# A fused attention and expert kernel: residual added by VectorE, gates spread by transfers, far rows of two heads sent inside SBUF

### Which function is being tuned?

```python
mod = (silu(c) @ wmod).reshape(8, 6, 1, -1)
sa, ca, ga, sb, cb, gb = (mod[:, i] for i in range(6))
ga = (2 * (ga >= 0) - 1) * jnp.maximum(jnp.abs(ga), 0.25)     # gb likewise
h = layernorm(x) * (1 + ca) + sa
q, k, v = h @ Wq, h @ Wk, h @ Wv                              # 16 heads of 64
weights = softmax(q @ k.T + rel_emb[bucket(key - query)])     # no scaling
x = x + ga * ((weights @ v) @ Wo)
h = layernorm(x) * (1 + cb) + sb
top = argmax(softmax(h @ gate_w.T))                           # one of 2 experts
masked = h * one_hot(top)
routed = sum_e(relu(masked @ w1[e] + b1[e]) @ w2[e] + b2[e])
x = x + gb * (routed + relu(h @ sw1 + sb1) @ sw2 + sb2)
```

### What was edited?

- x is no longer put in PSUM by an identity product. The first output product starts the accumulation, and VectorE adds x afterwards (`add_rows`); statistics, normalisation and the feed-forward products wait for that sum.
- The sum of x and the gated second bias, VectorE's work before, goes to GpSimd (`keep_rows`) and into a new tile `y`, which is stored.
- The gates are written to DRAM and read back into all partitions; the diagonals, the ones product and the copy out of PSUM are gone.
- The gate arithmetic has two drains instead of four, and the product with the second bias moved to GpSimd (`b2_row`).
- The far rows of heads 0 and 1 go from SBUF to SBUF; those of the other 14 heads go through DRAM as before, but later.
- Many calls trade places in the written order of every engine: on ScalarE the exponentials of the bias row and two weight copies stand ahead of the first high parts; on TensorE `project_rest(0, 0)` stands ahead of the first rough scores, and `late_modulation` no longer waits for the first maxima; in the loop over pairs one or two neighbours are exchanged on each engine; at the end `token_product(0, 1)` to `(6, 1)` come earlier, `keep_rows` and the two halves of the output addition come later.

Core of the diff:

```diff
-        gate_diag = sb("gate_diag", [P, 3 * P])
         gate_rows = sb("gate_rows", [P, 3 * P])
-        gates = sb("gates", [P, 6])
-        b2_sum = sb("b2_sum", [P, 2])
-        b2g = sb("b2g", [P, 1])
+        gates = sb("gates", [P, 8])
+        y = sb("y", [P, S])
...
         @block.sync
+            def far_rows_in(h):
+                o = cols_b(h // 2, h % 2)
+                sp.dma_start(op_b[FAR_ROW:B_ROWS, o:o + S], far_stage[h * FAR_ROWS:(h + 1) * FAR_ROWS, :]).then_inc(far_first[h], 16)
+
             sp.wait_ge(qkv_hi, nth(0, 1))
             spread_a_hi(0, 0, first_spread)
             sp.wait_ge(far_step, 7)
-            sp.dma_start(far_scratch, far_stage[:, :]).then_inc(far_out, 16)
+            far_rows_in(0)
             sp.wait_ge(bias_row, 1)
             sp.dma_start(bias_scratch, eb_row[:, :]).then_inc(bias_out, 16)
-            spread_a_hi(0, 1, spread_a[0])
             sp.wait_ge(*lo_part_done(0, 0))
             spread_a_lo(0, 0, first_spread)
+            spread_a_hi(0, 1, spread_a[0])
-            sp.wait_ge(far_out, 16)
-            sp.dma_start(op_b[FAR_ROW:B_ROWS, :].rearrange("p (s c) -> p s c", c=2 * S)[:, :, 0:S],
-                         far_scratch.rearrange("(s p) c -> p s c", p=FAR_ROWS)).then_inc(far_in, 16)
...
+            far_rows_in(1)
             max_rows_in(0)
+            sp.dma_start(far_scratch, far_stage[:, :]).then_inc(far_out, 16)
             spread(1)
+            sp.wait_ge(far_out, 16)
+            sp.dma_start(op_b[FAR_ROW:B_ROWS, 4 * S:].rearrange("p (s c) -> p s c", c=2 * S)[:, :, 0:S],
+                         far_scratch[2 * FAR_ROWS:P, :].rearrange("(s p) c -> p s c", p=FAR_ROWS)).then_inc(far_in, 16)
+            sp.wait_ge(gates_ready, 1)
+            sp.dma_start(gate_scratch.rearrange("k p -> p k"), gates[:, 0:3]).then_inc(gates_out, 16)
             load_pair(4)
             for it in range(PAIRS):
                 if it < LAST:
                     biases_in(sp, it + 1)
                 if it + 5 < PAIRS:
                     load_pair(it + 5)
+                if it == 0:
+                    sp.wait_ge(gates_out, 16)
+                    sp.dma_start(gate_rows[:, :], gate_scratch.rearrange("k p -> (k p)").unsqueeze(0).to_broadcast([P, 3 * P])
+                                 ).then_inc(rows_in, 16)
...
         @block.gpsimd
+            def b2_row():
+
+                pool.wait_ge(rows_in, 16)
+                pool.tensor_tensor(gate_rows[:, 2 * P:3 * P], gate_rows[:, 2 * P:3 * P], gate_rows[:, P:2 * P],
+                                   ALU.mult).then_inc(b2_ready, 1)
+
+            def keep_rows(half):
+
+                pool.wait_ge(x_sum, half + 1)
+                pool.wait_ge(b2_ready, 1)
+                pool.tensor_tensor(y[:, HALVES[half]].rearrange("p (t c) -> p t c", c=P),
+                                   x[:, HALVES[half]].rearrange("p (t c) -> p t c", c=P),
+                                   gate_row(2, 2), ALU.add).then_inc(x_kept, 1)
...
-            ffn_weights_lo(4)
             ffn_gated(5)
+            gate_weights_lo()
             lo_unit(0)
...
+            ffn_weights_lo(4)
             inverse_std(1, 0)
+            b2_row()
+            keep_rows(0)
             ffn_weights_lo(5)
+            keep_rows(1)
             inverse_std(1, 1)
...
         @block.scalar
-            def gate_diagonals():
-                act.wait_ge(gates_ready, 1)
-                for k, scale in enumerate((gates[:, 0:1], gates[:, 1:2], b2g[:, 0:1])):
-                    mm = act.activation(gate_diag[:, k * P:k * P + P], ident, ACT.Copy, scale=scale)
-                mm.then_inc(diag_done, 1)
-
-            def gate_rows_out():
-                act.wait_ge(spread_gate, 1)
-                act.activation(gate_rows[:, :], TURN[:, 0:3 * P], ACT.Copy).then_inc(rows_done, 1)
...
-            pair_hi_part(0, 0)
-            pair_hi_part(0, 1)
             act.wait_ge(rel_mm, 1)
             act.activation(eb_row[:, :], BIAS_BANK[0:H, 0:OFFS], ACT.Exp).then_inc(bias_row, 1)
             qk_weights_hi(1)
+            pair_hi_part(0, 0)
+            pair_hi_part(0, 1)
+            qk_weights_hi(2)
             lo_part(0, 0)
...
         @block.vector
-                raw, size, sign = mod[:, 2:6:3], gates[:, 2:4], gates[:, 4:6]
+                raw, above, below = mod[:, 2:6:3], gates[:, 3:5], gates[:, 5:7]
                 dve.wait_ge(mod_out, 1)
-                dve.tensor_scalar(size, raw, -1.0, None, ALU.mult)
-                dve.tensor_scalar(sign, raw, 0.0, 2.0, ALU.is_ge, ALU.mult)
+                dve.tensor_scalar(above, raw, 0.25, None, ALU.max)
+                dve.tensor_scalar(below, raw, -0.25, None, ALU.min)
                 dve.tensor_scalar(mod[:, 4:5], mod[:, 4:5], 1.0, None, ALU.add)
-                dve.tensor_tensor(b2_sum[:, 0:1], b2T[:, 0:1], b2T[:, 1:2], ALU.add)
+                dve.tensor_tensor(gates[:, 7:8], b2T[:, 0:1], b2T[:, 1:2], ALU.add)
                 dve.drain()
-                dve.tensor_tensor(size, size, raw, ALU.max)
-                dve.tensor_scalar(sign, sign, -1.0, None, ALU.add)
-                dve.tensor_tensor(b2_sum[:, 1:2], b2_sum[:, 0:1], b2T[:, 2:3], ALU.add)
+                dve.scalar_tensor_tensor(above, raw, 0.0, above, ALU.is_ge, ALU.mult)
+                dve.scalar_tensor_tensor(below, raw, 0.0, below, ALU.is_lt, ALU.mult)
+                dve.tensor_tensor(gates[:, 2:3], gates[:, 7:8], b2T[:, 2:3], ALU.add)
                 dve.drain()
-                dve.tensor_scalar(size, size, 0.25, None, ALU.max)
-                dve.drain()
-                dve.tensor_tensor(gates[:, 0:2], size, sign, ALU.mult)
-                dve.drain()
-                dve.tensor_tensor(b2g[:, :], gates[:, 1:2], b2_sum[:, 1:2], ALU.mult).then_inc(gates_ready, 1)
+                dve.tensor_tensor(gates[:, 0:2], above, below, ALU.add).then_inc(gates_ready, 1)
...
-            def keep_rows(half):
-                dve.tensor_tensor(x[:, HALVES[half]].rearrange("p (t c) -> p t c", c=P),
-                                  RESID_BANKS[half][:, HALVES[half]].rearrange("p (t c) -> p t c", c=P),
-                                  gate_row(2, 2), ALU.add).then_inc(x_kept, 1)
+            def add_rows(half):
+
+                dve.wait_ge(resid, half + 1)
+                dve.tensor_tensor(x[:, HALVES[half]], x[:, HALVES[half]], RESID_BANKS[half][:, HALVES[half]],
+                                  ALU.add).then_inc(x_sum, 1)
 
             def rows_out(half):
 
                 dve.wait_ge(down_done, CHUNKS * (half + 1))
                 dve.wait_ge(x_kept, half + 1)
-                dve.tensor_tensor(x[:, HALVES[half]], x[:, HALVES[half]], RESID_BANKS[half][:, HALVES[half]],
+                dve.tensor_tensor(y[:, HALVES[half]], y[:, HALVES[half]], RESID_BANKS[half][:, HALVES[half]],
...
+            tops(1, 0)
             gates_from_mod()
-            tops(1, 0)
             band(0, 0, 0)
...
         @block.tensor
-            def keep_x(half):
-
-                if half == 0:
-                    pe.wait_ge(*projection_read(LAST, 2))
-                else:
-                    pe.wait_ge(top_done, 8 * PAIRS)
-                pe.matmul(RESID_BANKS[half][:, HALVES[half]], ident, x[:, HALVES[half]], start=True, stop=False)
-
-            def spread_the_gates():
-
-                pe.wait_ge(diag_done, 1)
-                pe.wait_ge(mrow_done, 2)
-                pe.matmul(TURN[:, 0:3 * P], ones[:, :], gate_diag[:, :], start=True, stop=True).then_inc(spread_gate, 1)
...
             def token_product(n, half):
+                if n == 0 and half == 0:
+                    pe.wait_ge(*projection_read(LAST, 2))
+                if n == 0 and half == 1:
+                    pe.wait_ge(top_done, 8 * PAIRS)
                 o = n * PAIR_COLS + WO
                 for t in (2 * half, 2 * half + 1):
                     mm = pe.matmul(RESID_BANKS[half][:, t * P:t * P + P], ctxT[:, n * S + t * P:n * S + t * P + P],
-                                   w_raw[:, o:o + P], start=False, stop=n == LAST and t % 2 == 1)
+                                   w_raw[:, o:o + P], start=n == t % 2 == 0, stop=n == LAST and t % 2 == 1)
...
             def down(i):
-                    pe.wait_ge(x_kept, half + 1)
-                    pe.wait_ge(ln[1]["xn"], 2 * half + 2)
+                    pe.wait_ge(x_sum, half + 1)
...
             keep_warm(bank[2], WARM_HEAD[4])
-
-            for t in range(TPB):
-                first_rough_scores(0, t)
-            pe.wait_ge(ln[0]["lo"], 2)
             pe.wait_ge(minus_filled, 1)
             project_rest(0, 0)
+            first_rough_scores(0, 0)
+            first_rough_scores(0, 1)
+            first_rough_scores(0, 2)
+            first_rough_scores(0, 3)
+            project_rest(0, 1)
             first_rough_scores(1, 0)
-            project_rest(0, 1)
+            first_rough_scores(1, 1)
+            project(1, 0)
             pe.wait_ge(top_done, TPB)
```

(208 more changed lines are left out.)

101 lines of the change are left out of this document (43 added, 58 removed).

### Where does the old version spend its time?

How to read it: one execution, slowest core, us unless ns; L and a number is a source line. 1 busy time by engine, 2 the same in 40 slices (tenths; PEclk the granted TensorE clock), 3 DMA queues, 4 the chain that set the end, 5 groups by cost and what they waited for, 6 DMA issues and landing times.

```text
span 134.7 us, 4023 instructions; the slowest of 8 cores (134.0 to 134.7 us)
## 1 busy us (share of the span) xinstructions
PE 126.9 (94%) x1506; PEld 84.2 (63%) x1507; DVE 111.3 (83%) x258; ACT 80.7 (60%) x223; POOL 90.3 (67%) x110
## 2 busy tenths in 40 slices
PE   6998986979999999999999999999999999999991
PEld 2353342437367466665765756658879996999990
DVE  0767978999899999999999999978654696999861
ACT  4226367395759559578786476783846712777450
POOL 1236115669599979999999999999999954020000
PEclk9999999999999999999999999999999999999999
DMA  3995679980785792495288399298020000000011
GB/s 96 220 171 167 157 154 231 215 150 34 156 173 107 172 242 98 101 210 125 60 181 161 85 198 170 49 204 186 18 78 5 0 5 0 0 5 2 5 39 39
DMA packets 11523, 15.06 MB, mean 112 GB/s; under 512 B 1456, under 2 KB 7632, under 8 KB 11504
## 3 DMA queue, kind: packets, MB, share of 16 engines
q1 hardware_dynamic: 11216, 14.57, 49.2%
q10 hardware_dynamic: 288, 0.23, 0.6%
HBM read 8.06 MB, written 0.43 MB: 63 GB/s over the span
## 4 chain that ended last, share of the span: by engine, by line
PE 55%; POOL 25%; DVE 9%; issue 6%; ACT 3%; DVEq 0%; ACTq 0%
POOL probs_lo L562 19%; PE twin L1256 5%; PE twin L1385 4%; PE twin L1507 4%; PE twin L1396 3%; PE twin L1365 3%; DVE row_max L1008 3%; PE twin L1421 3%; PE twin L1423 2%; PE twin L1422 2%; PE twin L1548 2%; PE twin L1553 2%; PE twin L1569 2%; PE twin L1568 2%; PE twin L1567 2%
## 5 line engine op out<-in xcount | busy, mean ns | idle before, releaser
L562 POOL TENSOR_TENSOR probs_lo<-probs 128x512 f16<-128x512 f32 x56 | 56.7, 1044 | 4.5 <-DVE probs L1018 4.3
L1008 DVE TENSOR_REDUCE row_max<-twin 128x2 f32<-128x1024 f32 x28 | 34.2, 1221 | 0.3 <-PE twin L1365 0.2
L705 ACT ACTIVATE probs<-twin 128x294 f32<-128x294 f32 (+1 forms) x56 | 20.1, 360 | 10.2 <-PE twin L1396 9.8
L1018 DVE TENSOR_TENSOR probs<-twin,exp_bias 128x218 f32<-128x218 f32 (+1 forms) x56 | 23.6, 440 | 2.6 <-ACT twin L707 2.3
L707 ACT ACTIVATE twin<-twin 128x218 f32<-128x218 f32 (+1 forms) x56 | 22.9, 409 | 0.0
L1421 PEld LDWEIGHTS twin<-v_hi,probs 128*128 128x128 bf16 x224 | 20.4, 97 | 2.5 <-POOL probs_lo L562 1.4
L1421 PE MATMUL twin<-v_hi,probs 128*128 128x65 f16 x224 | 21.8, 194 | 0.2 <-POOL probs_lo L562 0.2
L1422 PE MATMUL twin<-v_lo,probs 128*128 128x64 f16 x224 | 21.7, 193 | 0.0
L1423 PE MATMUL twin<-v_hi,probs_lo 128*128 128x65 f16 x224 | 21.7, 193 | 0.0
L1385 PE MATMUL twin<-op_a 128*128 128x512 f16 x56 | 21.4, 383 | 0.2 <-DMA op_b<-parts 0.2
L1396 PE MATMUL twin<-op_b 73*128 73x512 f16 x56 | 21.3, 380 | 0.0
(11 more groups left out here) (165 smaller groups left out, 309.3 us busy)
## 6 DMA issues: line engine op xcount, KB each, us to landing
op_a<-parts SPq DMA_DIRECT2D x32, 128.0 KB, 2.5
w_raw<-in_w SPq DMA_DIRECT2D x13, 256.0 KB, 4.3
exp_bias<-bias_scratch SPq DMA_DIRECT2D x8, 384.0 KB, 5.4
op_b<-parts SPq DMA_DIRECT2D x16, 128.0 KB, 2.4
x<-in_x SPq DMA_DIRECT2D x1, 256.0 KB, 3.5
w_raw<-in_w SPq DMA_DIRECT2D x2, 128.0 KB, 6.0
wmod<-in_wmod SPq DMA_DIRECT2D x1, 256.0 KB, 7.7
out_y<-x SPq DMA_DIRECT2D x2, 128.0 KB, 2.1
```

The costliest lines, as they stand in the source:

```text
L562: pool.tensor_tensor(probs_lo[:, o:o + S], probs[:, o:o + S], probs[:, o:o + S].bitcast(BF16)[:, 1:2 * S:2], ALU.subtract).then_inc(lo_poo ...
L705: act.activation(probs[:, o + q0:o + q1], st_bank(n, hh, kt)[:, q0:q1], ACT.Exp)
L1008: dve.reduce_max(row_max[:, t:t + TPB + 1:TPB], ROUGH[:, :].rearrange("p (h c) -> p h c", c=S), AXX).then_inc(top_done, 2)
L1018: dve.tensor_tensor(probs[:, o + q0:o + q1], st_bank(n, hh, kt)[:, q0:q1], exp_bias[:, g2 - c0:g2 - c0 - (q1 - q0):-1], ALU.mult).then_inc ...
```

### How fast was the old version?

| | before |
| --- | --- |
| median of 3 runs | 136.48 us (136.46 to 136.59) |
| profiled execution | 136.59 us, span 134.7 us (8 cores: 134.0 to 134.7) |
| granted TensorE clock | 1.0 on all cores |
| busy: TensorE, VectorE, ScalarE, GpSimd | 126.9, 111.3, 80.7, 90.3 us |
| chain that ended last | TensorE 55%, GpSimd 25%, VectorE 9%, issue 6%, ScalarE 3% |
| largest line of that chain | GpSimd low part of probabilities (L562), 19% |

### What was predicted before the run?

From 32 us to near 100 us no engine has room, the chain running over TensorE to 61 us, then GpSimd. Gains 0.5 + 0.6 + 0.4 - 0.2 = 1.3 us give 135.2 us, range 133.8 to 136.8 us.

### Did it help?

The edit cost 13.1% of the run time.

| | before | after |
| --- | --- | --- |
| median | 136.47 us (136.45 to 136.59, 4 runs) | 154.78 us (153.42 to 156.37, 4 runs) |
| ratio after / before | | 1.1307 (95% interval 1.123 to 1.1383) |
| profiled execution, span | 136.59 us, 134.7 us | 153.42 us, 151.6 us |
| spans of the 8 cores | 134.0 to 134.7 us | 148.9 to 151.6 us |
| mean granted TensorE clock | 1.0 on all cores | 0.941 to 0.944 on all cores |

The account below looks back on a forecast made before the run.

Parts of the forecast that it names:

- less gate arithmetic: On the chain at 20 us: two drains fewer and one maximum moved ahead save 1.0 us, of which 0.5 us is counted.
- no ones product: TensorE at 33 us: dropping this 0.84 us product gains about 0.6 us before GpSimd becomes the limit.
- no identity product: The half at 102.81 us, behind GpSimd's long stretch, gains 0.43 us; the half inside that stretch brings nothing.
- an added step of VectorE: Ahead of each half's statistics: a 128x256 addition of about 0.42 us, mostly covered by token products, costs 0.2 us.
- the transfers of the far rows and of the gates: Transfers of far rows and gates are waited for late and cost nothing.
- The forecast counterweight: Before the long stretch: first maxima come 1 us later, so GpSimd might start no earlier; part of the slower case.
- GpSimd's work sets the pace of the long stretch: From 61 us to 100 us the chain of waits runs over GpSimd, its subtractions following each other without a gap.
- The strongest way to a slower kernel: GpSimd starts no earlier and the step before the second normalisation costs fully in both halves: 137.0 us; slower overall 0.18.

### Why was the prediction wrong?

The prediction was 135.2 us with a range up to 136.8 us; the kernel takes 154.78 us. Its sum had four terms (less gate arithmetic 0.5 us, no ones product 0.6 us, no identity product 0.4 us, an added step of VectorE -0.2 us), and it put the cause of the outcome at nothing with one sentence: that the transfers of the far rows and of the gates are waited for late and so cost nothing.

**That step failed.** The gates' write is 1.5 KB, but it turns three columns of an SBUF tile into rows in DRAM, so it consists of 384 words of 4 bytes, side by side at the target. It was issued at 25.70 us and landed at 43.38 us. Until then next to nothing else arrived: from 30 to 43 us the core moved 0.17 MB, before 1.61 MB, and TensorE, which needs the row maxima of the second pair of heads ("max rows", sent by a transfer) for its scores, ran out of work. With this write alone added to the kernel before, read by nobody and awaited only at the end, the kernel took 151.17 us instead of 136.62 us; with the changed kernel's gates spread by the ones product again, and all its other parts kept, it took 136.53 us (ratio 0.9952, interval 0.9915 to 0.9988). So the write is the cause, by both ways of testing it: added alone it costs 14.6 us (151.17 - 136.62), and without it, its wait and its read the 18.3 us of the change (154.78 - 136.47) are gone.

**Waiting later hardly helps.** The prediction priced a transfer by who waits for it. With the wait and the read moved one pair later the kernel still took 152.08 us, and the max rows, issued from 30.21 us on without any wait for the gates, took 17.7 us to land. The pending words hold up the core's other transfers: in the kernel before with the words added, weights needed 18.1 us to land in the median (5.8 us with the words spaced out). Even the issuing stalls: in the run with the later wait SyncE spent 6.65 us on the two issues of max rows that take it 1.31 us in the kernel before. It is data packets that are held, too: among the 2 KB packets of the slowest core of after, whose median is 0.11 us, one took 14.65 us. The Trainium skill, "DMA: Bandwidth & Descriptors", in "Queues, rings and completion order", states that the increment of a semaphore lands only after every earlier write from that DMA engine, across its queues; the trace of the run with the later wait fits that, since max rows bound for SBUF were not reported while the words were under way. Beside the 14.6 us there are 3.7 us more (18.3 - 14.6); moving the wait and the read of 192 KB for the gate rows later brought back 2.7 us (154.78 - 152.08, the latter one run). In after SyncE issued the max rows only at 43.77 us, right behind that read, and they needed another 5.82 us. What the rest is no run shows.

**What makes the words slow is that they are neighbours in DRAM.** With each word 512 bytes from the next, and the same 11923 packets in the kernel, they cost nothing (136.65 us, landing in 4.8 us); side by side in SBUF also nothing (136.57 us, landing in 3.0 us). In the changed kernel, as 128 neighbouring pieces of 12 bytes, they land in 6.8 us and the kernel takes 143.91 us. That is 53 ns a piece, and 46 ns for the 384 words (17.68 us); more pieces side by side take longer. That they are served one after another is a guess from these two means. The records of the packets themselves are short: the 128 pieces of 12 bytes ran between 27.23 and 27.77 us, at most 9 ns each, and landed at 31.74 us; in after 400 packets of 4 bytes ran between 26 and 28 us, 15 us before the landing. So the time does not pass in the packets' records but behind them. What the memory does meanwhile the runs don't show, nor how near two words must be to cost this, nor whether the eight cores, which all write at this moment, make it worse.

**Then the clock.** TensorE did 3.52 us of work in the 19 us from 32 to 51 us, and the granted clock fell to its lower level, 0.50 from 38 to 51 us (1.2 of 2.4 GHz). When work came back, a score product took 0.43 us where it takes 0.22 us warm, and the stretch from 51 to 60 us ran at 0.78; at that mean its 9.00 us do the work of 9.00 x 0.78 = 7.0 us, so the cold restart costs about 2 us of the 18.3 us (an estimate). The Trainium skill, "TensorE: Matmul & The Clock Gate", in "Part 1: The HAM clock gate", names the same two levels and idleness as what leads to the lower one, and the trace agrees. The prediction had no term for a clock that follows from a stall.

**The gains were about the right size, so far as they can be seen.** A gain of 1.3 us was forecast for all parts together. With the gates spread by the ones product again, one of these terms (0.6 us) is not in that kernel; of the cores of its profiled run those that kept the clock need 133.3 us in the mean, before's eight 134.4 us, 1.1 us less, where 0.5 + 0.4 - 0.2 = 0.7 us were forecast. No run took the parts one by one; the traces show of them:

- Gate arithmetic: the operation that gives the two gates took 0.99 us before and 0.16 us after. The prediction read the 0.99 us as the operation's own cost; the trace points elsewhere. It ran from 20.96 to 21.95 us, and an operation of GpSimd from 20.78 to 21.93 us. The other two slow ones of these small operations, 0.48 us before and 0.41 us after, also end 0.03 us behind one of GpSimd, while those beside no operation of GpSimd take about 0.16 us. The whole gate arithmetic became 1.4 us shorter (3.00 us before, 1.64 us after); by this reading 0.9 us of it was time beside GpSimd ((0.99 - 0.16) + (0.48 - 0.16) - (0.41 - 0.16)), and only the rest was drains and operations. That GpSimd held VectorE up is inferred from these times; no run tests it. With the ones product put back, the first product with the position bias starts 2.2 us earlier on the best core and 0.35 us earlier on the slowest (21.10 and 22.95 us, before 23.30 us); 0.5 us was forecast. What limits it on the slowest is the landing of the position bias, 5.54 us after its issue, which the prediction did not see.
- The forecast counterweight, that the first maxima come 1 us later, came true and cost nothing: those of the first head are turned by TensorE at 16.30 us, before at 15.27 us, but those of the whole first pair at 18.52 us, before at 18.70 us, and the first exact score product starts at 19.71 us, before at 20.32 us.
- The additions ahead of the statistics take 0.42 us each, as forecast. From the turn of the last pair's maxima (pair 7, as pairs are counted from 0) to the end it is 39.7 us before (134.7 - 94.96) and 39.6 us after (151.6 - 112.05), so the tail keeps its length: gain and loss there cancel to 0.1 us, where a gain of 0.2 us (0.4 - 0.2) was forecast.
- That GpSimd's work sets the pace of the long stretch was read rightly: from pair 2 to pair 7 after needs 53.1 us, before 53.9 us.

The gain is partly given back: in the kernel with the ones product TensorE is idle for 1.76 of 4 us from 22 to 26 us on the slowest core, and its mean clock is 0.65 in the 4 us after that. Four of its eight cores lost clock in such a place, and in each of its ten runs at least one core did. That this is why the median of its runs is 136.53 us, and not what the cores at full clock would give, is argued from the order in time; no run filled the gap, and a core that was busy for less of that stretch (2.52 us) kept its clock where one that was busy for more (2.83 us) lost it.

The strongest way to a slower kernel that the prediction named, 137.0 us by late maxima and the added step, is not what happened. The range was built from the schedule of the compute engines alone.

### What carries over to other kernels?

Price a transfer by its pieces and by where they lie, not by its bytes or by who waits for it: a store that writes single words side by side into DRAM (here a transposed store of three columns) can hold up a core's other transfers, loads that have nothing to do with it among them. Where a small tile has to be turned, turn it on an engine, send it within SBUF, or space the words out in DRAM; added to the kernel before, the last two left it at 136.57 and 136.65 us beside 136.58 us (the reading back is not in these numbers). And ask of each stall whether TensorE stays idle through it, since the work behind it may then start at half the clock, as it did here.

### What did the runs show of the hardware that was not expected?

- 384 words of 4 bytes side by side in DRAM: 15.43 to 17.68 us to land on the eight cores. With the wait for them moved later, a transfer of max rows issued 5 us after them (30.92 us, the words at 25.52 us) still took 17.7 us to land. 128 pieces of 12 bytes, side by side: 6.8 us. 384 words, 512 bytes apart: 4.8 us. 3 x 128 words side by side in one SBUF row: 3.0 us for each of the three.
- The Trainium skill, "DMA: Bandwidth & Descriptors", in "Specifications", says that transfers under 512 bytes make the engine read, modify and write. Four bytes at a spacing of 512 bytes cost nothing measurable here (136.65 against 136.58 us), so it is the neighbourhood, not the size alone, that costs.
- Packets count the pieces: adding the transfer raised the packets of the kernel from 11523 to 11923; 400 is the sum of 384 words and 16, which fits semaphore increments. The Trainium skill, "DMA: Bandwidth & Descriptors", in "Rules for kernel authors", states that a last dimension that isn't contiguous becomes one descriptor per element; the trace agrees.
- Small operations of VectorE that run beside one of GpSimd can last until it ends: 0.99, 0.48 and 0.41 us in place of about 0.16 us, each ending 0.03 us or less behind GpSimd's. That the one holds the other is inferred from these times.
